# Three-stage audio tower on one core: the first stage (pooled attention) written anew, with scores as 32-row products of three head pairs in three PSUM banks, an unrolled program and a new order of steps on every engine

## The chip, the cores and the metric

One Trainium2 chip, one core of it. The metric is the device time of one execution in microseconds (us), the median of three runs. Engines are named as in the profile: PE (TensorE), DVE (VectorE), ACT (ScalarE), POOL (GpSimd), SP (the queue that issues most transfers).

## What is computed

64 batches of 256 tokens with 192 features go through three stages. The change is in the first alone: an attention with 12 heads of 16 features, whose 256 queries are pooled by a maximum to 64.

```python
qkv = x @ w_qkv.T + b_qkv                        # 256 tokens, 3 x 12 heads x 16
q = q.reshape(B, HEADS, num_windows, Q_STRIDE, WINDOW_SIZE, head_dim).max(axis=3)   # 64 queries
attn = softmax(einsum('bhwqd,bhwkd->bhwqk', q * scale, k))
o = einsum('bhwqk,bhwkd->bhwqd', attn, v)
h = o.reshape(...) @ w_proj.T + b_proj
h = h + attention_with_relative_bias(layernorm(h))      # second stage
h = h + mixture_of_16_experts(layernorm(h))             # third stage
```

## The kernel before

`audio_tower` (L1790) runs `pool_attention` (L163), `local_attention`, `experts` and `combine` one behind the other, each in a block that all engines leave before the next begins. This text is about `pool_attention`.

Its unit is a **tile** of two batches, 512 tokens; there are NT = 32 tiles. Features stand in two groups g of 96 partitions, 6 heads each; two neighbouring heads make a **pair** of 32 features, so a group has three pairs and a tile has six pairs for each batch b. The steps of a tile are these:

- SP loads x (`load`, L254). ACT rounds it to fp32r (`round_x`, L423, L424), POOL and DVE make the low parts (L600, L481).
- PE projects q and k, five matmuls for each of two groups (`project_qk`, L300), and v for four blocks of 128 tokens (`project_v`, L315 to L319), through two PSUM banks p_psA. DVE pools q out of PSUM (`pool_q`, L489) and writes it into `qpad` (`pad_q`, L502): for each pair a 96-row stationary operand in which all heads but the two of the pair are zeroed by `qmask`, so 3 x 128 columns for a group and batch. ACT copies k (`copy_k`, L442), DVE v (`copy_v`, L556, L559).
- PE makes the scores (`score`, L332): for each b and each u of three, two matmuls of 96 x 128 by 256 keys into the bank p_psS number u. DVE takes the row maxima (`row_max`, L512), ACT the exponentials (`exps`, L431), DVE inverts the sums (`invert`, L519), POOL scales the probabilities (`normalise`, L611).
- PE transposes them (`transpose_p`, L347) through two banks p_psT; ACT copies four of six out (`copy_pT`, L450), DVE two (L526). PE weighs v with them (`weigh`, L367) in products that have 32 columns of the array each, at psO[i * PC:(i + 1) * PC], i being the pair's place in its group. DVE selects heads in two steps (`select_heads`, L534, L537), PE projects out (`project_out`, L379), DVE adds the bias into `hall` (`copy_out`, L545).

A float32 matmul is two records in the trace, a transpose and an fp32r matmul one each. In `weigh` the six pairs j stand at i = 0, 1, 2, 0, 1, 2; each has two float32 matmuls, four records. So one call `weigh(k, b, u)` has four records at one place and four at the next.

The order of the work is written by hand: each engine has a `body(i)` that names its steps for the tiles i - 2 to i + 2, and `sweep` (L66) runs it over the tiles, with the middle ones in a hardware loop of two bodies, whose semaphore counts are computed in registers. PE's body has six score steps for one tile, with other work between them, and `weigh` in three runs of 16, 24 and 8 records.

After the loop ACT rounds the expert biases (L470), POOL makes their low part (L626) and stores both (L629); that ends the block. The second stage's first rows are L781 and L1060. Its own score step (L839) has this form, which the trace therefore holds too:

```python
for g in range(G):
    for i in range(PG):
        pair = slice(i * PC, (i + 1) * PC)
        mm = nc.tensor.matmul(psS[i][:, g, :], qpad[pair, n % 2, g, b, :, :]..., kr[pair, n % 2, g, b, :], start=True, stop=True)
```

with 192 moving columns and three banks.

Of the kernel before, what the change touches and what calls it, by code (L numbers as in the profile page):

```python
# [4 lines left out]
F32 = mybir.dt.float32  # L5
# [9 lines left out]
Q = 64  # L15
# [147 lines left out]
def pool_attention(nc, hall, table, rows, biases, ident, hmask, qmask, lw, a):  # L163


    with ExitStack() as c:
# [16 lines left out]
        qmax = sb("p_qmax", [GC, G, 2, Q])  # L183
        qpad = sb("p_qpad", [GC, 2, G, 2, PG * 2 * Q])
# [13 lines left out]
        ringA = [ps(f"p_psA{n}", [128, 512]) for n in range(2)]  # L198
        scores = [ps(f"p_psS{n}", [128, 2, N]) for n in range(3)]
        ringT = [ps(f"p_psT{n}", [128, 4, 128]) for n in range(2)]  # L200
# [12 lines left out]
        s_vp = sem("p_v_part_done")  # L213
        s_wh = sem("p_wqk_high_done")
        s_wl = sem("p_wqk_low_done")
        s_xh = sem("p_x_high_done")
        s_xal = sem("p_xA_low_done")
        s_xbl = sem("p_xB_low_done")
        s_x = [sem(f"p_x_in{n}") for n in range(2)]
        s_qk = sem("p_qk_mm")  # L220
        s_v = sem("p_v_mm")
# [3 lines left out]
        s_vsb = sem("p_v_done")  # L225
        s_s = sem("p_scores_mm")
        s_mx = sem("p_max_done")
        s_exp = sem("p_exp_done")
# [3 lines left out]
        s_ta = sem("p_pT_by_act")  # L232
        s_tv = sem("p_pT_by_dve")
        s_pv = sem("p_pv_mm")
        s_osel = sem("p_osel_half")
# [6 lines left out]
        loads = ((bqk[:, :], a["bqk"]), (qmask[:, :, :], a["qmask"]), (wv[:, 0, :], a["wqkvT"][0:128, 2 * D:]),  # L242
                 (wv[0:64, 1, :], a["wqkvT"][128:D, 2 * D:]), (wv[64:128, 1, :], a["wqkvT"][128:D, 2 * D:]), (bv[:, :], a["bv"]), (ident[:, :], a["ident"]),
                 (hmask[:, :], a["hmask"]), (wproj[:, :, :], a["wprojT"]), (bproj[:, :], a["bproj"]))
        W_ALL = 16 * len(loads)

        with nc.Block() as block:

            @block.sync
            def _(sp):  # L250
# [3 lines left out]
                def load(k):  # L254
                    if not k.on(NT):
                        return
                    wait(sp, s_xal, k.n - 1)
                    wait(sp, s_xbl, k.n - 1)
                    cols = bass.ds(k.n * TOK, TOK)
                    for dst, src in ((x[:, k.par, 0, :], a["xT"][0:128, cols]),  # L260
                                     (x[0:64, k.par, 1, :], a["xT"][128:D, cols]),
                                     (x[64:128, k.par, 1, :], a["xT"][128:D, cols])):
                        sp.dma_start(dst, src).then_inc(s_x[k.par], 16)

                load(At(0))
# [3 lines left out]
                sweep(sp, NT, lambda k: load(k + 1), lead=0, lag=0)  # L269
# [9 lines left out]
            def _(pe):  # L279
                pe.wait_ge(s_wl, 1)  # L280

                def project_qk(k, which):

                    if not k.on(NT):
                        return
                    if which == 0:
                        pe.wait_ge(s_xh, 2 * k.n + 2)
                        pe.wait_ge(s_xal, k.n + 1)
                        pe.wait_ge(s_xbl, k.n + 1)
                    for g in range(G):  # L290
                        n = 2 * which + g
                        if n < 2:
                            wait(pe, s_vsb, 4 * k.n + n - 1)
                        else:
                            pe.wait_ge(s_qmax, 2 * k.n + g + 1)
                        w = slice(which * D + g * GC, which * D + (g + 1) * GC)
                        parts = ((wqkh[:, 0, w], xah), (wqkh[:, 0, w], xal), (wqkl[:, 0, w], xah),
                                 (wqkh[:, 1, w], xbs), (wqkl[:, 1, w], xbs))
                        for q, (lhsT, rhs) in enumerate(parts):
                            last = nc.tensor.matmul(ringA[n % 2][0:GC, :], lhsT, rhs[:, k.par, :],  # L300
                                                    start=q == 0, stop=q == len(parts) - 1)
                        last.then_inc(s_qk, 1)

                def project_v(k, t):

                    if not k.on(NT):
                        return
                    if k.c == 0 and t == 0:
                        pe.wait_ge(s_wvl, 1)
                    if t < 2:  # L310
                        pe.wait_ge(s_kT, 2 * k.n + t + 1)
                    else:
                        pe.wait_ge(s_vsb, 4 * k.n + t - 1)
                    tok = slice(t * 128, (t + 1) * 128)
                    nc.tensor.matmul(ringA[t % 2][:, 0:2 * D], xah[:, k.par, tok], wvs[:, 0, :, :],  # L315
                                     start=True, stop=False)
                    nc.tensor.matmul(ringA[t % 2][:, 0:D], xal[:, k.par, tok], wvs[:, 0, 0, :],
                                     start=False, stop=False)
                    nc.tensor.matmul(ringA[t % 2][:, 0:2 * D], xbs[:, k.par, tok], wvs[:, 1, :, :],  # L319
                                     start=False, stop=True).then_inc(s_v, 1)  # L320

                def score(k, b, u):
                    if not k.on(NT):
                        return
                    if b == 0 and u == 0:
                        pe.wait_ge(s_qpad, 4 * k.n + 4)
                        pe.wait_ge(s_kT, 2 * k.n + 2)

                    wait(pe, s_exp, 12 * k.n + 6 * (b - 1) + 2 * u + 2)
# [7 lines left out]
                def transpose_p(k, b, u):  # L337
                    if not k.on(NT):
                        return
                    n = 3 * b + u  # L340

                    s, per, before = ((s_tv, 2, 0), (s_ta, 4, 0), (s_ta, 4, 1),
                                      (s_tv, 2, 1), (s_ta, 4, 2), (s_ta, 4, 3))[n]
                    wait(pe, s, per * k.n + before)
                    pe.wait_ge(s_p, 6 * k.n + n + 1)
                    for m in range(4):
                        last = nc.tensor.transpose(  # L347
                            ringT[n % 2][:, m, :],
                            p[:, b, 2 * u + m // 2, (m % 2) * 128:(m % 2 + 1) * 128], ident[:, :])
                    last.then_inc(s_t, 1)  # L350

                def weigh(k, b, u):

                    if not k.on(NT):
                        return
                    if b == 0 and u == 0:
                        wait(pe, s_h, k.n)
                    if u == 0:
# [1529 lines left out]
```

## Time and profile before

| | us |
|---|---|
| median of three runs | 1534.51 |
| the three runs | 1533.95, 1534.51, 1544.51 |
| the profiled execution: its time | 1536.55 |
| the profiled execution: its span, first to last instruction | 1534.7 |

The profiled execution is one run, looked at instruction by instruction; its own time is 1.85 us above its span and 2.04 us above the median. A row of a timeline gives the start in us from the span's first instruction, then the duration; for PE, consecutive matmuls overlap, so what a matmul costs its engine is read from start to start. Mean clock granted to TensorE: 0.883 of full.

### The profile page before, as it was taken

To read this page: it belongs to the slowest core of one execution; us is meant where nothing else is said; L and a number is where in the kernel's file an instruction comes from. 1 tells how busy PE (TensorE), PEld (TensorE's weight loads), DVE (VectorE), ACT (ScalarE), POOL (GpSimd) and SP (SyncE) were. 2 spreads that over 40 slices of the span, in tenths; PEclk is the share of its full clock that TensorE was granted. 3 is DMA by queue.
4 is the path that set the end of the run, shared out by engine and by line. 5 is a ranking of instruction groups with operands and counts; after the bars stand their busy time and mean duration, and the time that the engine had idled before them with its cause. 6 is when DMAs were issued, how large, how long until landed. Compare 5 with 4: busy or idle time off the path is not lost. (4 is left out here: it accounts for less than half of the span.)

```text
span 1534.7 us, 32327 instructions
## 1 busy us (share of the span) xinstructions
PE 1292.5 (84%) x9134; PEld 1064.5 (69%) x9135; DVE 1092.2 (71%) x3191; ACT 778.7 (51%) x2277; POOL 835.9 (54%) x1115
## 2 busy tenths in 40 slices
PE   6999999999999997997988898734788888888850
PEld 5888888888888886776866777623677676767640
DVE  5777777777777774567767767734777878888848
ACT  4555555555555554665655655513544444444420
POOL 3433444443334434255776767763467777777744
PEclk9999999999999998777787878755679999999975
DMA  3110000010000201545655555403522222222239
GB/s 96 33 29 27 27 27 27 27 40 28 27 27 27 72 10 44 124 90 110 123 104 105 105 110 112 107 12 110 168 85 84 85 81 85 84 86 84 84 96 363
DMA packets 150432, 121.53 MB, mean 79 GB/s; under 512 B 69813, under 2 KB 131959, under 8 KB 149320
## 3 DMA queue, kind: packets, MB, share of 16 engines
q1 hardware_dynamic: 132040, 87.16, 21.8%
q0 software_dynamic: 18320, 33.48, 7.3%
q8 instruction: 36, 0.59, 0.2%
q14 instruction: 36, 0.29, 0.1%
HBM read 73.73 MB, written 47.54 MB: 79 GB/s over the span
## 5 line engine op out<-in xcount | busy, mean ns | idle before, releaser
L431 ACT ACTIVATE p_p<-p_psS,p_negmax 128x256 f32<-128x256 f32 x384 | 178.0, 469 | 201.6 <-DVE p_negmax L512 201.5
L332 PE MATMUL p_psS<-p_kT,p_qpad 96*128 96x256 f32 x768 | 200.6, 383 | 0.0
L611 POOL TENSOR_SCALAR p_p<-p_p,p_inv 128x256 f32<-128x256 f32 x384 | 194.3, 523 | 0.0
L609 POOL TENSOR_TENSOR p_idle<-p_inv 128x1 f32<-128x1 f32 x64 | 12.4, 193 | 332.2 <-DVE p_inv L519 332.2
L1730 POOL DMA_INDIRECT expert_out<-e_y,e_target x144 | 146.9, 1020 | 85.0 <-ACT e_y L1583 57.5
L1722 POOL DMA_INDIRECT e_row<-token_rows,e_source x144 | 151.1, 1049 | 54.2 <-issue 31.9
L1500 PE MATMUL e_psF<-e_w,e_x_high 128*128 x432 | 144.7, 390 | 28.1 <-DVE e_x_low L1655 19.8
L1568 ACT ACTIVATE e_sig<-e_glu 128x192 f32<-128x192 f32 x144 | 52.4, 364 | 215.8 <-DVE e_glu L1663 213.0
L1337 POOL DMA_INDIRECT slot_table<-l_entry,l_sloti x128 | 142.5, 1113 | 35.1 <-issue 35.1
L332 PEld LDWEIGHTS p_psS<-p_kT,p_qpad 96*128 96x128 f32 x768 | 132.9, 190 | 16.6 <-issue 6.1
L512 DVE TENSOR_REDUCE p_negmax<-p_psS 128x2 f32<-128x512 f32 x192 | 129.2, 673 | 1.7 <-PE p_psS L332 1.7
L347 PE MATMUL p_psT<-ident,p_p 128*128 128x128 f32 x768 | 113.6, 277 | 2.0 <-ACT p_pT L450 1.9
L1500 PE MATMUL e_psY<-e_w,e_act_high 128*128 x432 | 105.1, 314 | 12.1 <-issue 6.0
L1500 PEld LDWEIGHTS e_psF<-e_w,e_x_high 128*128 128x128 f32 x432 | 76.2, 200 | 54.7 <-issue 54.4
L347 PEld LDWEIGHTS p_psT<-ident,p_p 128*128 128x128 f32 x768 | 88.4, 140 | 21.4 <-issue 12.5
L1500 PE MATMUL e_psF<-e_w,e_x_low 128*128 (+1 forms) x288 | 102.8, 357 | 0.0
L1500 PEld LDWEIGHTS e_psY<-e_w,e_act_high 128*128 128x128 f32 x432 | 76.6, 200 | 35.1 <-issue 35.0
L450 ACT ACTIVATE p_pT<-p_psT 128x512 f32<-128x512 f32 x128 | 76.4, 597 | 44.9 <-PE p_psT L347 42.7
L489 DVE TENSOR_REDUCE p_qmax<-p_psA 96x128 f32<-96x512 f32 x64 | 44.0, 687 | 76.8 <-PE p_psA L300 76.8
L975 ACT ACTIVATE l_sq<-l_psS 128x384 f32<-128x384 f32 x192 | 79.4, 485 | 26.7 <-PE l_psS L839 26.7
L1305 POOL TENSOR_TENSOR l_p<-l_z,l_inv 128x768 f32<-128x768 f32 x32 | 47.2, 1474 | 83.3 <-DVE l_inv L1123 83.0
L1689 DVE TENSOR_TENSOR e_act_low<-e_psA,e_act_high 128x128 fp32r<-128x128 f32 x144 | 42.0, 292 | 70.7 <-ACT e_act_high L1576 70.7
(184 smaller groups left out, 3685.4 us busy)
## 6 DMA issues: line engine op xcount, KB each, us to landing
rel_scratch<-l_sq SPq DMA_DIRECT2D x64, 384.0 KB, 5.8
l_bias<-rel_scratch SPq DMA_DIRECT2D x128, 96.0 KB
c_part<-expert_out SPq DMA_DIRECT2D x8, 1536.0 KB, 17.4
e_w_raw<-in_w SPq DMA_DIRECT2D x16, 576.0 KB, 3.8
p_x<-in_xT SPq DMA_DIRECT2D x32, 256.0 KB, 2.9
p_x<-in_xT SPq DMA_DIRECT2D x64, 128.0 KB, 2.9
token_rows<-l_row SPq DMA_DIRECT2D x32, 96.0 KB
out<-hall SPq DMA_DIRECT2D x8, 384.0 KB, 7.7
```

Of the source, the lines that this page charges most:

```text
L332: last = nc.tensor.matmul(scores[u][:, m, :], qpad[:, k.par, g, b, i * 128:(i + 1) * 128], kT[:, k.par, g, b * N:(b + 1) * N], start=True, ...
L347: last = nc.tensor.transpose(ringT[n % 2][:, m, :], p[:, b, 2 * u + m // 2, (m % 2) * 128:(m % 2 + 1) * 128], ident[:, :])
L431: nc.scalar.activation(p[:, b, j, :], scores[j // 2][:, j % 2, :], ACT.Exp, bias=negmax[:, b, j:j + 1], scale=1.0, accum_out=total[:, b, j ...
L450: nc.scalar.activation(pT[:, b, 4 * u:4 * u + 4, :], ringT[n % 2][:, :, :], ACT.Copy).then_inc(s_ta, 1)
L512: nc.vector.tensor_reduce(negmax[:, b, 2 * u:2 * u + 2], scores[u][:, :, :], AX.X, ALU.max, negate=True).then_inc(s_mx, 1)
L611: last = nc.gpsimd.tensor_scalar(p[:, b, j, :], p[:, b, j, :], inv[:, b, j:j + 1], 1.0, ALU.mult, ALU.mult)
L975: nc.scalar.activation(sq[:, n % 2, b, i::PG, :], psS[i][:, :, :], ACT.Copy).then_inc(s_sq, 1)
L1337: nc.gpsimd.indirect_dma_start(table[:, :], bass.IndirectOffsetOnAxis(sloti[:, n, j:j + 1], 0), lw.entry[:, n, j, :], None).then_inc(s_sc, 16)
L1500: last = nc.tensor.matmul(dst, lhsT, weights(m, k), start=q == 0, stop=q == len(parts) - 1)
L1568: nc.scalar.activation(sig[:, k.par, :], glu[:, k.par, :], ACT.Sigmoid, scale=ALPHA)\
L1722: nc.gpsimd.indirect_dma_start(x[:, k.ring, :], None, rows[:, :], bass.IndirectOffsetOnAxis(source[:, k.n:k.n + 1], 0))\
L1730: nc.gpsimd.indirect_dma_start(places[:, :], bass.IndirectOffsetOnAxis(target[:, k.n:k.n + 1], 0), y[:, k.ring, :], None).then_inc(s_sent[ ...
```

## The change

`pool_attention` is written anew. What it does to the work:

- **Scores.** `qpad` has 128 columns for each group and batch. A pair is addressed by its 32 partitions, `pair(u)`, and the three pairs of a group go to three banks in turn, group 0 and then group 1. So bank u now holds pair u of both groups (before: pairs 2u and 2u + 1). `pad_q` writes a third of what it wrote, with `hmask` in place of `qmask`, which is gone with its load.
- **Weighing.** One call for a batch, 24 records at a stretch: eight at place 0, eight at place 1, eight at place 2.
- **Selecting heads.** The first of its two steps moves from DVE to ACT (`select_first`).
- **Program.** `sweep` is gone; every engine's list is a Python loop over NT + 3 rounds, without registers. Each has a new order; a tile's output product comes three rounds after its projections. q and k are projected in four separate steps, v in the order 1, 3, 2, 0. Waits are added where unrolling allows exact counts (`row_max` on the previous tile's exponentials, `exps` on its transposes, and so on).
- The other stages and the loads of x are as before.

```diff
-        qpad = sb("p_qpad", [GC, 2, G, 2, PG * 2 * Q])
+        qpad = sb("p_qpad", [GC, 2, G, 2, 2, Q])
...
-                    for m in range(2):
-                        g, i = (2 * u + m) // PG, (2 * u + m) % PG
-                        last = nc.tensor.matmul(
-                            scores[u][:, m, :], qpad[:, k.par, g, b, i * 128:(i + 1) * 128],
-                            kT[:, k.par, g, b * N:(b + 1) * N], start=True, stop=True)
-                    last.then_inc(s_s, 1)
+                    for g in range(G):
+                        for u in range(3):
+                            if g == 0:
+                                wait(pe, s_ex, 6 * n + 3 * (b - 1) + u + 1)
+                            mm = nc.tensor.matmul(psS[u][:, g, :],
+                                                  qpad[pair(u), n % 2, g, b, :, :].rearrange("p h w -> p (h w)"),
+                                                  kT[pair(u), n % 2, g, b * N:(b + 1) * N], start=True, stop=True)
+                            if g == 1:
+                                mm.then_inc(s_s, 1)
...
-                    for j in (2 * u, 2 * u + 1):
-                        g, i = j // PG, j % PG
-                        for kt in range(2):
-                            last = nc.tensor.matmul(
-                                psO[i * PC:(i + 1) * PC, (2 * g + b) * 128:(2 * g + b + 1) * 128],
-                                v[:, k.par, 2 * b + kt, j * PC:(j + 1) * PC], pT[:, b, 2 * j + kt, :],
-                                start=kt == 0, stop=kt == 1)
+                    for u in range(3):
+                        done, per, nth = pT_by[3 * b + u]
+                        pe.wait_ge(done, per * n + nth)
+                        for g in range(G):
+                            for kt in range(2):
+                                last = nc.tensor.matmul(
+                                    psO[pair(u), (2 * g + b) * 128:(2 * g + b + 1) * 128],
+                                    v[:, n % 2, 2 * b + kt, g * GC + u * PC:g * GC + (u + 1) * PC],
+                                    pT[:, b, 4 * u + 2 * g + kt, :], start=kt == 0, stop=kt == 1)
...
+                for c in range(NT + 3):
+                    transpose_p(c - 2, 0, 2)
+                    project_q(c, 1)
+                    project_out(c - 3)
+                    transpose_p(c - 2, 1, 0)
+                    project_q(c, 0)
+                    transpose_p(c - 2, 1, 1)
+                    weigh(c - 2, 0)
+                    score(c - 1, 1)
+                    transpose_p(c - 2, 1, 2)
+                    project_v(c, 1)
+                    project_k(c, 0)
+                    weigh(c - 2, 1)
+                    project_v(c, 3)
+                    project_v(c, 2)
+                    transpose_p(c - 1, 0, 0)
+                    project_k(c, 1)
+                    transpose_p(c - 1, 0, 1)
+                    project_v(c, 0)
+                    score(c, 0)
...
+                def select_first(n):
+                    if not here(n):
+                        return
+                    act.wait_ge(s_pv, 2 * n + 2)
+                    wait(act, s_oT, n)
+                    nc.scalar.activation(osel[:, :, :],
+                                         psO[0:GC, :].rearrange("p (m h w) -> p m h w", h=2, w=Q)[:, :, 0, :],
+                                         ACT.Identity, scale=hmask[:, 0:1]).then_inc(s_os, 1)
...
+                    copy_pT(c - 3, 1, 2)
+                    round_xb(c)
+                    exps(c - 2, 1, 0)
+                    copy_k(c - 1, 0)
+                    exps(c - 2, 1, 1)
+                    exps(c - 2, 1, 2)
+                    copy_pT(c - 2, 0, 0)
+                    select_first(c - 3)
+                    copy_k(c - 1, 1)
...
                     for b in range(2):
-                        nc.vector.scalar_tensor_tensor(
-                            out=qpad[:, k.par, g, b, :].rearrange("p (m w) -> p m w", w=Q),
-                            in0=qmax[:, g, b, :].unsqueeze(1).broadcast_to([GC, 2 * PG, Q]),
-                            scalar=bqk[:, g:g + 1], in1=qmask[:, :, :],
-                            op0=ALU.add, op1=ALU.mult).then_inc(s_qpad, 1)
+                        last = nc.vector.scalar_tensor_tensor(
+                            out=qpad[:, n % 2, g, b, :, :],
+                            in0=qmax[:, n % 2, g, b, :].unsqueeze(1).broadcast_to([GC, 2, Q]),
+                            scalar=bqk[:, g:g + 1], in1=hmask[:, 2:4].unsqueeze(2).broadcast_to([GC, 2, Q]),
+                            op0=ALU.add, op1=ALU.mult)
+                    last.then_inc(s_qpad, 1)
```

PE before, inside the loop body, from the step `score(i, 1, 0)` on (psS0 to psS2 are the three score banks, psO the bank of the weighed values; x8 counts matmuls):

```order
L332 MATMUL p_psS0<-p_kT,p_qpad 128x256 x2
L367 MATMUL p_psO<-p_pT,p_v 32x128 x8
L361 REGISTER_ALU
L367 MATMUL p_psO<-p_pT,p_v 32x128 x4
L63 REGISTER_ALU
L332 MATMUL p_psS1<-p_kT,p_qpad 128x256 x2
L315 MATMUL p_psA0<-p_wv_high_low,p_xA_high 128x384
L317 MATMUL p_psA0<-p_wv_high_low,p_xA_low 128x192
L319 MATMUL p_psA0<-p_wv_high_low,p_xB_high_low 128x384
L367 MATMUL p_psO<-p_pT,p_v 32x128 x4
```

PE after the change, the same place of a middle round, from `weigh(c - 2, 0)` on:

```order
L383 MATMUL p_psO<-p_pT,p_v 32x128 x12
L351 MATMUL p_psS0<-p_kT,p_qpad 128x256
L351 MATMUL p_psS1<-p_kT,p_qpad 128x256
L351 MATMUL p_psS2<-p_kT,p_qpad 128x256
L351 MATMUL p_psS0<-p_kT,p_qpad 128x256
L351 MATMUL p_psS1<-p_kT,p_qpad 128x256
L351 MATMUL p_psS2<-p_kT,p_qpad 128x256
L365 MATMUL p_psT1<-ident,p_p 128x128 x4
L333 MATMUL p_psA1<-p_wv_high_low,p_xA_high 128x384
```

The two matmuls in a row to one bank have become six that change the bank each time, and the 12 weighing matmuls of a batch stand together.

ACT before, the end of the loop body (the copies of k, the exponentials of the second batch, the copies of transposed probabilities):

```order
L442 ACTIVATE p_kT<-p_psA1,p_bqk 96x512
L429 REGISTER_ALU
L431 ACTIVATE p_p,p_total<-p_psS0,p_negmax 128x256 x2
L429 REGISTER_ALU
L431 ACTIVATE p_p,p_total<-p_psS1,p_negmax 128x256 x2
L429 REGISTER_ALU
L431 ACTIVATE p_p,p_total<-p_psS2,p_negmax 128x256 x2
L449 REGISTER_ALU
L450 ACTIVATE p_pT<-p_psT0 128x512 x2
```

ACT after the change, the end of a round:

```order
L465 ACTIVATE p_pT<-p_psT1 128x512
L434 ACTIVATE p_xB_high_low<-p_x 128x512
L444 ACTIVATE p_p,p_total<-p_psS0,p_negmax 128x256 x2
L457 ACTIVATE p_kT<-p_psA0,p_bqk 96x512
L444 ACTIVATE p_p,p_total<-p_psS1,p_negmax 128x256 x2
L444 ACTIVATE p_p,p_total<-p_psS2,p_negmax 128x256 x2
L465 ACTIVATE p_pT<-p_psT0 128x512
L473 ACTIVATE p_osel<-p_psO,hmask 96x256
L457 ACTIVATE p_kT<-p_psA1,p_bqk 96x512
```

The second copy of k (bank psA1) stood ahead of the second batch's exponentials and now stands last, behind the new step on p_osel.

## Rows read from the trace of the kernel before

**Rows 1.** The page: busy tenths and granted clock in 40 slices of 38.4 us.

```profile
PE   6999999999999997997988898734788888888850
PEclk9999999999999998777787878755679999999975
```

**Rows 2.** Busy us in a stretch: length, PE, PEld, DVE, ACT, POOL, clock, DMA.

```profile
370.00:550.00 180.00, 180.00 (x1320) 146.82 (x1315) 132.04 (x280) 103.20 (x321) 76.49 (x150) 1.00 0.13 38
```

**Rows 3.** Waits from 200 to 360 us: us in total, times, longest.

```profile
ACT p_p L431 <- DVE p_negmax L512: 56.6, 36, 2.6
...
PEld p_psO L367 <- ACT p_pT L450: 3.0, 9, 0.3
```

**Rows 4.** Timeline of PE over one tile: start, duration, what.

```profile
239.47 0.39 PE L300 MATMUL p_psA<-p_xA_high,p_wqk_high 128*96 128x512 f32 x1
...
241.78 1.03 PE L347 MATMUL p_psT<-ident,p_p 128*128 128x128 f32 x8
242.65 1.03 PE L332 MATMUL p_psS<-p_kT,p_qpad 96*128 96x256 f32 x4
243.61 1.10 PE L367 MATMUL p_psO<-p_pT,p_v 128*32 128x128 f32 x24
244.65 1.13 PE L332 MATMUL p_psS<-p_kT,p_qpad 96*128 96x256 f32 x4
...
246.17 0.64 PE L367 MATMUL p_psO<-p_pT,p_v 128*32 128x128 f32 x8
246.73 0.66 PE L347 MATMUL p_psT<-ident,p_p 128*128 128x128 f32 x4
247.23 1.03 PE L332 MATMUL p_psS<-p_kT,p_qpad 96*128 96x256 f32 x4
...
248.56 1.03 PE L332 MATMUL p_psS<-p_kT,p_qpad 96*128 96x256 f32 x4
...
252.84 1.06 PE L367 MATMUL p_psO<-p_pT,p_v 128*32 128x128 f32 x16
253.83 0.66 PE L347 MATMUL p_psT<-ident,p_p 128*128 128x128 f32 x4
...
257.50 0.39 PE L300 MATMUL p_psA<-p_xA_high,p_wqk_high 128*96 128x512 f32 x1
```

**Rows 5.** Timeline of PE: eight score records together.

```profile
28.48 1.89 PE L332 MATMUL p_psS<-p_kT,p_qpad 96*128 96x256 f32 x8
```

**Rows 6.** Timeline of PE in the second stage: its 32-row scores and their neighbours.

```profile
640.19 0.49 PE L883 MATMUL l_psO<-l_wo,l_oT 96*128 96x192 f32 x2
640.61 0.93 PE L839 MATMUL l_psS<-l_k_rel,l_qpad 32*128 32x192 f32 x12
641.47 0.44 PE L851 MATMUL l_psT<-ident,l_p 128*128 128x128 f32 x2
```

**Rows 7.** Groups by line and shape, 200 to 360 us: busy, mean ns, idle before.

```profile
L502 DVE SCALAR_TENSOR_TENSOR p_qpad<-p_qmax,p_bqk,qmask 96x384 f32<-96x384 f32 x36 | 22.7, 670 | 0.0
...
L534 DVE TENSOR_SCALAR p_osel<-p_psO,hmask 96x256 f32<-96x256 f32 x9 | 4.3, 479 | 6.5 <-PE p_psO L367 6.5
```

**Rows 8.** Timeline of ACT: durations of its steps.

```profile
241.45 0.46 ACT L431 ACTIVATE p_p<-p_psS,p_negmax 128x256 f32<-128x256 f32 x1
...
241.90 0.67 ACT L442 ACTIVATE p_kT<-p_psA,p_bqk 96x512 f32<-96x512 f32 x1
...
254.53 0.60 ACT L450 ACTIVATE p_pT<-p_psT 128x512 f32<-128x512 f32 x1
255.02 0.62 ACT L423 ACTIVATE p_xA_high<-p_x 128x512 fp32r<-128x512 f32 x1
```

**Rows 9.** Timeline: the stage's first matmul, ACT's bias rounding, the next stage's start.

```profile
10.17 0.71 PE L300 MATMUL p_psA<-p_xA_high,p_wqk_high 128*96 128x512 f32 x1 [10.17 <-POOL p_xA_low L600]
...
592.64 0.67 ACT L470 ACTIVATE p_expert_bias_high_low<-p_expert_bias 16x576 fp32r<-16x576 f32 x1
...
598.18 0.33 SPq L781 DMA_DIRECT2D e_upto<-in_upto  x1
```

More of the change, by code:

```diff
@@ L374, in project_out, with project @@
-                def project_out(k):
-                    if not k.on(NT):
-                        return
-                    pe.wait_ge(s_oT, k.n + 1)
+                def project(bank, n, w, done):
+                    parts = ((wqkh[:, 0, w], xah), (wqkh[:, 0, w], xal), (wqkl[:, 0, w], xah),
+                             (wqkh[:, 1, w], xbs), (wqkl[:, 1, w], xbs))
+                    for m, (lhsT, rhs) in enumerate(parts):
+                        last = nc.tensor.matmul(psA[bank][0:GC, :], lhsT, rhs[:, n % 2, :],
+                                                start=m == 0, stop=m == len(parts) - 1)
+                    last.then_inc(done, 1)
@@ new lines, in transpose_p @@
+                def transpose_p(n, b, u):
+                    if not here(n):
+                        return
+                    m = 3 * b + u
+                    evicted, per, nth = pT_by[(m - 2) % 6]
+                    wait(pe, evicted, per * (n - 1 if m < 2 else n) + nth)
+                    pe.wait_ge(s_p, 6 * n + 3 * b + u + 1)
+                    for q in range(4):
+                        last = nc.tensor.transpose(psT[m % 2][:, q, :],
+                                                   p[:, b, 2 * u + q // 2, (q % 2) * 128:(q % 2 + 1) * 128],
+                                                   ident[:, :])
+                    last.then_inc(s_t, 1)
@@ new lines, in weigh @@
+                def weigh(n, b):
+                    if not here(n):
+                        return
+                    if b == 0:
+                        wait(pe, s_h, n)
+                    for t in (2 * b, 2 * b + 1):
+                        pe.wait_ge(s_v, 4 * n + nth_v[t])
+                    for u in range(3):
[7 more added lines that the diff above has]
+                                    pT[:, b, 4 * u + 2 * g + kt, :], start=kt == 0, stop=kt == 1)
+                    last.then_inc(s_pv, 1)
@@ L378, in project_out @@
+                def project_out(n):
+                    if not here(n):
+                        return
+                    pe.wait_ge(s_oT, n + 1)
                     for g in range(G):
@@ L435, in copy_k, with round_xb @@
-                def copy_k(k, g):
-                    if not k.on(NT):
-                        return
-                    if k.c == 0 and g == 0:
+                    act.wait_ge(s_x[n % 2], 48 * (n // 2 + 1))
+                    wait(act, s_vm, 4 * (n - 1))
+                    nc.scalar.activation(xah[:, n % 2, :], x[:, n % 2, 0, :], ACT.Copy).then_inc(s_xa, 1)
+                def round_xb(n):
+                    if not here(n):
+                        return
+                    nc.scalar.activation(xbs[:, n % 2, :], x[:, n % 2, 1, :], ACT.Copy).then_inc(s_xb, 1)
@@ new lines, in exps @@
+                def exps(n, b, u):
+                    if not here(n):
+                        return
+                    act.wait_ge(s_mx, 6 * n + 3 * b + u + 1)
+                    wait(act, s_t, 6 * (n - 1) + 3 * b + u + 1)
+                    wait(act, s_inv, 2 * (n - 1) + b + 1)
+                    for g in range(G):
+                        j = 2 * u + g
+                        last = nc.scalar.activation(p[:, b, j, :], psS[u][:, g, :], ACT.Exp,
+                                                    bias=negmax[:, b, j:j + 1], scale=1.0,
+                                                    accum_out=total[:, b, j:j + 1])
+                    last.then_inc(s_ex, 1)
```

448 lines of the change are left out of this document (198 added, 250 removed).

## The prediction

> **What bounds the kernel now.** I read the page's slices first. In the first 15 of 40 slices, the first stage, PE is busy nine tenths or more at the full granted clock of 2.4 GHz [rows 1]; the clock falls only later, in stages that the change leaves alone. A stretch of 180 us in the middle of the stage confirms it: PE 180.00, DVE 132.04, ACT 103.20, POOL 76.49, clock 1.00 [rows 2]. A busy PE need not be a limit, since matmul ends are modelled, so the waits come next: ACT waits for DVE's maxima and those for PE, while of PE's own waits the longest kind is 3.0 us in 160 [rows 3]. PE's timeline settles it. The same matmul stands at 239.47 and at 257.50, so a tile takes 18.03 us [rows 4], and PE's steps follow one another with no hole. 32 tiles make 577.0 us; from the first matmul at 10.17 to the next stage at 598.18 [rows 9] it is 588.0, so run-in and tail cost 11.0 us. The question is PE's time for a tile after the change, and whether the others let PE run as densely.
>
> **Scores, removed.** Eight records take 1.89 us where four take 1.03 [rows 4, 5], so a record of 256 columns costs 0.215. A tile has 24: 5.16 us. Check: 247.23 to 248.56 is one score step and one v block, 1.33 us, which leaves a plausible 0.47 for v.
>
> **Scores, added.** Again 24 records in two blocks of 12, but on 32 rows each, in three row groups and three banks. The second stage shows this form with 192 columns: 12 records begin at 640.61 and the next step at 641.47, 0.86 us in all [rows 6]. Twelve full-height records at 0.215 would be 2.58, so the row groups do run side by side. Each group has four records in line; 64 more columns in each are 0.215 x 64/256 = 0.054, so 0.22 more: 1.08. Going in costs about 0.09 (the records at 640.19 are 0.16 apart, so they end at about 640.52). A block is then 1.17, two are 2.34. Bounds: 0.86 each if nothing scales, 2.58 each if nothing overlaps. I take 1.17, since only the column count differs. Saved: 2.8 us a tile.
>
> **Weighing.** Before there are three blocks, next start minus start: x24 1.04, x8 0.56, x16 0.99 [rows 4]. Going in costs 0.10 (242.65 plus 4 x 0.215 is 243.51, the block starts at 243.61) and going out delays the next step by 0.10 or 0.06 (first row 1.13 for 1.03, 0.66 for 0.60 as the x8 of 1.03 implies). Sum 1.24 + 0.72 + 1.15 = 3.1. After: two x24 blocks. In the old x24 the order is 4, 4, 4, 4, 4, 4 over three places, and 24 records take 1.04 where eight transposes, with as many moving columns each, take 0.87 (241.78 to 242.65): three places work at once. The new order is 8, 8, 8. If PE looks ahead over 16 records as well, a block stays 1.24, and 2.5 replaces 3.1: 0.6 saved. This is the least sure term and a rival below.
>
> PE's dense tile is then 18.03 - 2.8 - 0.6 = 14.6 us. Projections, transposes and the output product keep their counts; the number of changes between full and split array is about the same.
>
> **The other engines.** DVE has 132.04/180 x 18.03 = 13.2 us a tile, ACT 10.3, POOL 7.7 [rows 2]. The padding of q is four instructions of 0.63 us busy [rows 7] at a third of the width: it saves between 0 and 1.7; I take 1.1, nearest to width. The moved head selection takes 0.48 from DVE and adds it to ACT [rows 7]. So DVE 11.6 (bounds 11.0 to 12.8), ACT 10.8, all under 14.6. Their work hides behind PE's if the order lets it. I laid one round out step by step. The tight place is ACT's end of a round. From the moment PE ends `transpose_p(c - 2, 1, 2)`, ACT does one pT copy 0.60, one rounding 0.62, three pairs of exponentials 6 x 0.45 (241.45 to 241.90), two copies of k 0.67, one more pT copy 0.60 and the moved 0.48: 6.3 us, and `score(c, 0)` waits for its last copy [rows 7, 8]. PE needs for the steps between (two k and three v projections' worth, one weighing, two transposes) about 5 x 0.23 x 2 + 3 x 0.47 + 1.24 + 2 x 0.43 = 5.8 us. With 0.2 us for the two hand-overs ACT comes 0 to 0.7 us late, less because its steps overlap by about 0.1 each (254.53 plus 0.60 is past the next start, 255.02). I put 0.15 us of waiting on a tile: 14.75. Elsewhere the slack is over 0.3 us; score(c - 1, 1) follows the exponentials of b = 0 by more than 1 us.
>
> Added waits sit on things long done (a tile earlier). Should one bite, what is queued behind it is the rest of that engine's round. The removed register arithmetic stood under a busy PE and is worth nothing. x is loaded two tiles ahead in both programs, and SP issues the second stage's weights several tiles before it in both; hidden. That cover gone, PE would wait once for a landing.
>
> **Run-in and tail.** A tile stays one round longer in the pipeline, and the first tile's v now waits for the low part of the weights ahead of k. On the other side the last three rounds carry little. In the tail, ACT's bias rounding stood at 592.64, straight behind its last pT copy, and the next stage began 5.5 us later [rows 9]; now it stands behind ACT's head selection, which waits for the last weighing, 1 us later. I take 17 us for 11 (bounds 11 to 27).
>
> **Sum.** Against the profiled execution's 1536.55: 32 x (14.75 - 18.03) = -105.0, run-in and tail +6, so 1437.6. That execution is 2.0 above the median, so 1435.5 in the median's terms; I say 1436. Own range: PE dense and no longer run-in 1424; 15.3 us a tile and 27 us outside 1463.
>
> **Rival 1, the look-ahead fails (weighing in line).** Place: PE's blocks of 24. For it: no row shows PE running past 16 records of other places; the x8, x24 order needs 8. Against: nothing shows a limit either. If the places follow strictly, a block is 24 x 0.109 = 2.6 instead of 0.87, 1.75 more, 3.5 us a tile, 112 us: 1548, slower than before. Half a look-ahead gives 1492. It turns to slower when the 24 records of a block take more than 2.4 us.
> The Trainium skill, "TensorE: Matmul & The Clock Gate", Part 3, says that matmuls start and end strictly in program order; by that rule this rival would be the forecast. But the x8 row, four records at one place and four at the next, takes 0.64 where eight in line would take as long as the 1.03 of eight transposes [rows 4], so here the trace disagrees with it at a depth of four.
>
> **Rival 2, the evacuating engines bound.** DVE would need 80% of the time in a fixed order, and each late step passes to the next engine. For it: the ACT chain above, and one score block feeds all three banks at once, so the exponentials come in bunches. Against: the layout finds slack elsewhere. At 1 us more a tile 1468, at 2 us 1500.
> The Trainium skill, "TensorEngine Tiling (Array Packing)", Performance Considerations, warns of just this: tiling speeds the products, not the emptying of PSUM. Here DVE's 13.2 of 18.03 leaves 4.8 us, more than the 3.4 that PE loses.
>
> **Rival 3, the change does not do what it says.** If 32-row score records ran in line, PE keeps 5.16 us for them: 14.75 + 2.8 = 17.6, 1526. Rows 6 speak against it.
>
> **Chances.** Forecast 0.77; rival 2 0.12; rival 1 0.08, half of it with half a look-ahead; rival 3 0.01; faster than 1424 0.02. The range 1418 to 1478 holds the forecast and the milder half of rival 2. A measurement of this kernel can tell about 1% from no change. Faster by over 1% (below 1519): 0.93. Within 1% (rival 1 in full at 1548 is 0.9% up, rival 3 is 0.6% down): 0.05. Slower by over 1%: 0.02, rival 1 with waits on top.
>
> **What would show it.** Right: a tile at about 14.75 us from start to start of one matmul; 12-record score blocks of 1.1 to 1.2 us; 24-record weighing blocks of 1.04; PE at full clock and still the busiest; ACT's second k copy ending just as `score(c, 0)` could start; DVE near 80%; the next stage's first row at about 499. Wrong: weighing blocks near 2.8 us (rival 1), PE rows released by DVE or ACT for more than 0.5 us a tile (rival 2), score blocks of 2.6 us (rival 3), or a different time after the first stage, which I take to be unchanged.

## The result, and the profile after

The changed kernel takes 1486.16 us (median of four runs, 1484.2 to 1488.65) against 1534.23 us of the kernel before: a ratio of 0.968, 95% interval 0.963 to 0.973. It is faster, by half of what was forecast: -48 us where -98 was predicted, and outside the predicted range. The profiled execution took 1484.2 us, its span is 1482.4, the granted clock 0.879 of full.

The stretch from 190 to 370 us: length, then busy us (and records) of PE, PEld, DVE, ACT and POOL, clock, DMA share, GB/s:

```profile
190.00:370.00 180.00, 180.00 (x1446) 142.76 (x1443) 129.81 (x296) 114.83 (x363) 82.79 (x164) 1.00 0.12 34
```

PE is the bound as before [rows 1, 2]: 180.00 of 180 us at the full clock, DVE busy for 72%. So no rival that takes the bound away from PE has come true. The waits from 200 to 360 us (us in total, times, longest) say the same:

```profile
POOL p_idle L637 <- DVE p_inv L545: 84.0, 19, 4.7
ACT p_pT L465 <- PE p_psT L365: 52.9, 29, 2.8
...
PEld p_psO L383 <- DVE p_v L583: 3.9, 10, 0.4
...
PEld p_psS L351 <- ACT p_kT L457: 1.9, 10, 0.2
```

ACT waits for PE, and what PE waits for is 3.9 and 1.9 us in 160, about as much as before [rows 3]. The loss must lie inside PE's own work. PE's timeline over one tile (start, duration, what):

```profile
240.34 1.14 PE L351 MATMUL p_psS<-p_kT,p_qpad 32*128 32x256 f32 x12
241.41 0.66 PE L365 MATMUL p_psT<-ident,p_p 128*128 128x128 f32 x4
...
243.62 2.00 PE L383 MATMUL p_psO<-p_pT,p_v 128*32 128x128 f32 x24
245.54 0.45 PE L333 MATMUL p_psA<-p_wv_high_low,p_xA_high 128*128 128x384 f32 x1
...
254.84 1.99 PE L383 MATMUL p_psO<-p_pT,p_v 128*32 128x128 f32 x24
256.77 1.14 PE L351 MATMUL p_psS<-p_kT,p_qpad 32*128 32x256 f32 x12
```

Read from start to start, the same block of scores stands at 240.34 and 256.77, so a tile is 16.43 us (before 18.03 [rows 4]; forecast 14.75). A score block is 241.41 - 240.34 = 1.07. But 24 weighing records take 245.54 - 243.62 = 1.92 and 256.77 - 254.84 = 1.93, where the 24 records of before took 1.04 [rows 4]. That is 0.88 more in each of two blocks, and 1.77 us (unrounded) more in each of 32 tiles: 56.6 us.

Inside the second of these blocks, in four stretches of L383 on PE (busy, records that touch the stretch, clock, DMA share, GB/s):

```profile
254.80:255.27 0.47, 0.43 (x4) 1.00 0.00 0
255.27:255.74 0.47, 0.47 (x10) 1.00 0.00 0
255.74:256.20 0.46, 0.46 (x12) 1.00 0.00 0
256.20:256.67 0.47, 0.47 (x8) 1.00 0.00 0
```

The first stretch holds four records alone, the two in the middle 10 and 12 (counting each record that crosses a border twice), the last 8. Four records in line take 4 x 0.109 = 0.44 us. Read with the program's order, the three places never all worked at once: place 0 worked alone, then two places together, twice, then place 2 alone.

The stage's ends, from timelines of the three engines (in brackets the idle time ahead and what ended it):

```profile
9.61 0.71 PE L294 MATMUL p_psA<-p_xA_high,p_wqk_high 128*96 128x512 f32 x1 [9.61 <-DVE p_xB_high_low L504]
...
546.99 0.67 ACT L494 ACTIVATE p_expert_bias_high_low<-p_expert_bias 16x576 fp32r<-16x576 f32 x1
...
552.53 0.34 SPq L807 DMA_DIRECT2D e_upto<-in_upto  x1
```

The stage lasts 552.53 - 9.61 = 542.9 us (before 588.0 [rows 9]); 32 x 16.43 = 525.8, so 17.1 lie outside. The stage gives 45.1 of the 52.35 us between the two profiled executions, a start 0.6 earlier gives that much again, and the rest, 6.7, lies behind the stage, in code that was not changed.

### The profile page after: what moved, and what is told of

It reads as the page before. It is cut to its first block and busy times, and to the rows that moved or that the text cites. A ratio compares the mean times of both kernels' runs of the same rounds, so it can differ in the third digit from the quotient of the medians.

```text
span 1482.4 us, 31739 instructions
## 1 busy us (share of the span) xinstructions
PE 1241.8 (84%) x9134; PEld 1012.6 (68%) x9135; DVE 1047.7 (71%) x3159; ACT 784.4 (53%) x2309; POOL 832.9 (56%) x1115
## 5 line engine op out<-in xcount | busy, mean ns | idle before, releaser
L639 POOL TENSOR_SCALAR p_p<-p_p,p_inv 128x256 f32<-128x256 f32 x384 | 190.6, 515 | 0.0
L537 DVE TENSOR_REDUCE p_negmax<-p_psS 128x2 f32<-128x512 f32 x192 | 123.0, 683 | 39.9 <-PE p_psS L351 39.7
L383 PE MATMUL p_psO<-p_pT,p_v 128*32 128x128 f32 x1536 | 127.6, 276 | 0.1
L383 PEld LDWEIGHTS p_psO<-p_pT,p_v 128*32 128x32 f32 x1536 | 110.5, 109 | 17.6 <-DVE p_v L583 11.8
L365 PE MATMUL p_psT<-ident,p_p 128*128 128x128 f32 x768 | 118.2, 277 | 1.0 <-ACT p_pT L465 1.0
L1517 PE MATMUL e_psX<-ident,e_row 128*128 128x128 f32 x288 | 59.9, 291 | 37.6 <-DVE e_x_low L1681 29.4
```

The source lines that it names most:

```text
L365: last = nc.tensor.transpose(psT[m % 2][:, q, :], p[:, b, 2 * u + q // 2, (q % 2) * 128:(q % 2 + 1) * 128], ident[:, :])
L383: last = nc.tensor.matmul(psO[pair(u), (2 * g + b) * 128:(2 * g + b + 1) * 128], v[:, n % 2, 2 * b + kt, g * GC + u * PC:g * GC + (u + 1) ...
L537: nc.vector.tensor_reduce(negmax[:, b, 2 * u:2 * u + 2], psS[u][:, :, :], AX.X, ALU.max, negate=True).then_inc(s_mx, 1)
L639: last = nc.gpsimd.tensor_scalar(p[:, b, j, :], p[:, b, j, :], inv[:, b, j:j + 1], 1.0, ALU.mult, ALU.mult)
L1517: last = nc.tensor.transpose(psX[k.par][:, m * 128:(m + 1) * 128], x[:, k.ring, m * 128:(m + 1) * 128], ident[:, :])
```

## The experiments

Each kernel below is the changed kernel with the edit shown. Tile and block times are from start to start in the profiled execution; they repeat within 0.03 us and carry the verdicts. Kernels e1 to e4 ran on one chip, beside one set of runs of the kernel before (median 1536.12), e5 to e8 on another chip beside another set (1529.05). So whole times of the two groups are 7 us apart before any edit counts.

**e1: runs of four.** The order of the weighing alone: four records at place 0, four at 1, four at 2, and again.

```diff
-                    for u in range(3):
-                        done, per, nth = pT_by[3 * b + u]
-                        pe.wait_ge(done, per * n + nth)
-                        for g in range(G):
+                    for g in range(G):
+                        for u in range(3):
+                            if g == 0:
+                                done, per, nth = pT_by[3 * b + u]
+                                pe.wait_ge(done, per * n + nth)
```

> The changed kernel with the weighing of a batch in the order of places 0, 1, 2, 0, 1, 2, four records each, in place of eight, eight, eight. Theory Q (PE keeps about four records waiting for each place of the array; a fifth stops the issue of everything behind it until there is room): a block of 24 from its first record to the next step falls from 1.92 to about 1.04 us, a tile from 16.43 to about 14.7, the whole from 1486 to about 1430. Theory W (a semaphore wait inside the block stops the look-ahead, the order does not): the waits stand at records 1, 5 and 9, so the block stays above 1.5 us and the whole above 1465. Theory E (ACT and DVE take over as soon as PE is faster): the block falls to 1.04, but a tile stays above 15.5 us and PE's rows show releases by DVE or ACT; the whole above 1455.

Measured: 1435.81 us (1429.84 to 1436.86, four runs), ratio 0.934, interval 0.930 to 0.938. Its PE timeline, and two stretches of the first of these weighing blocks (L384 on PE):

```profile
240.63 1.14 PE L351 MATMUL p_psS<-p_kT,p_qpad 32*128 32x256 f32 x12
...
246.12 1.10 PE L384 MATMUL p_psO<-p_pT,p_v 128*32 128x128 f32 x24
247.16 1.14 PE L351 MATMUL p_psS<-p_kT,p_qpad 32*128 32x256 f32 x12
...
255.26 1.14 PE L351 MATMUL p_psS<-p_kT,p_qpad 32*128 32x256 f32 x12
```

```profile
246.10:246.60 0.50, 0.48 (x14) 1.00 0.00 0
246.60:247.10 0.50, 0.50 (x18) 1.00 0.00 0
```

A block is 1.04 again, with 14 records in its first 0.50 us where the changed kernel had 4 in 0.47, and a tile is 255.26 - 240.63 = 14.63. Same instructions, same bank, same waits: the order alone cost 1.80 us a tile. How can order cost that? A reading that fits: PE has room for about four records at each place, the one that runs among them. The fifth finds no room and holds up the issue of everything behind it, the other places' records too.

A rival is one limit for the whole array: PE has at most so many records under way, whatever their places. If room is for nine, the blocks get as long as measured, in runs of eight and in runs of four. But then place 1's first record, the ninth, would start beside place 0's first, and the changed kernel's first stretch holds four records alone. If room is for five, place 1 starts where the trace has it, but then e1's block would be 12 records in line instead of 8, by estimate 1.04 + 4 x 0.109 = 1.48 us, and 1.04 was measured. Room by place fits both.

**e2: the waits ahead.** The order 8, 8, 8 of the changed kernel, but all three waits on the copies of the transposed probabilities stand ahead of the first record, so that no wait lies inside a block.

```diff
                     for u in range(3):
                         done, per, nth = pT_by[3 * b + u]
                         pe.wait_ge(done, per * n + nth)
+                    for u in range(3):
                         for g in range(G):
```

> The changed kernel with its own order of eight, eight, eight records, but all three waits for transposed probabilities ahead of the first record. Theory Q: nothing changes, block 1.92 us, tile 16.4, whole about 1486. Theory W: the block falls to about 1.04, the whole to about 1430.

Measured: 1491.35 us (one run), and in the timeline of PE a block is as long as before the edit; a tile is 256.97 - 240.55 = 16.42.

```profile
243.83 1.99 PE L384 MATMUL p_psO<-p_pT,p_v 128*32 128x128 f32 x24
```

So it is not the waits inside the block.

**e3: runs of six.** As e2, with six records at each place and then two at each.

```diff
-                    for u in range(3):
-                        for g in range(G):
-                            for kt in range(2):
+                    for some in (((0, 0), (0, 1), (1, 0)), ((1, 1),)):
+                        for u in range(3):
+                            for g, kt in some:
```

> All waits ahead, order of six records at places 0, 1, 2 and then two at each. Theory Q: place 1 can begin two records after place 0 (0.24 us instead of 0.47), place 2 as much later, so the block is about 1.04 + 0.44 = 1.5 us, a tile about 15.6, the whole about 1459. Theory W: 1.04 and 1430, as without waits inside. A theory in which PE may not look past any second place in order (strict program order): 24 x 0.109 = 2.6 us, which the changed kernel's 1.92 already speaks against.

Measured: 1465.19 us (one run). PE's timeline:

```profile
242.37 1.56 PE L384 MATMUL p_psO<-p_pT,p_v 128*32 128x128 f32 x24
243.85 1.14 PE L351 MATMUL p_psS<-p_kT,p_qpad 32*128 32x256 f32 x12
...
257.90 1.56 PE L384 MATMUL p_psO<-p_pT,p_v 128*32 128x128 f32 x24
```

The block is 1.48, the tile 257.90 - 242.37 = 15.53; expected were 1.5 and 15.6. This run checks the depth between the two orders seen so far. At 0.109 us a record in line, a run of r records, with room for four at a place, holds up the next place by (r - 4) x 0.109, and there are two changes to a new place: 1.04 + 2 x 2 x 0.109 = 1.48 for six, 1.04 + 2 x 4 x 0.109 = 1.91 for eight (measured 1.92).

**e5: runs of two.** As e3, but the place changes after every two records, that is after every matmul.

```diff
-                        for g in range(G):
-                            for kt in range(2):
+                    for some in (((0, 0),), ((0, 1),), ((1, 0),), ((1, 1),)):
+                        for u in range(3):
+                            for g, kt in some:
```

> Weighing in runs of two records (one float32 matmul) at each place in turn. Theory Q (four records kept for each place): no more to win under a run of four, block 1.04 us, whole about 1436. Rival: shorter runs start the places sooner still or cost a change of place each, and the block differs by more than 0.1 us.

Measured: 1427.99 us (one run). PE's timeline:

```profile
245.05 1.07 PE L384 MATMUL p_psO<-p_pT,p_v 128*32 128x128 f32 x24
246.05 1.14 PE L351 MATMUL p_psS<-p_kT,p_qpad 32*128 32x256 f32 x12
```

The block is 1.00, the tile 14.59 (239.56 to 254.15): 0.04 a block less than runs of four. From four down, the run's length hardly counts.

**e6: the scores in runs of four.** e1, with the two groups' products to one bank next to each other: four score records at one row group in a row.

```diff
-                    for g in range(G):
-                        for u in range(3):
+                    for u in range(3):
+                        for g in range(G):
```

> On top of runs of four in the weighing: scores bank by bank, so four records at each group of 32 rows in a row, where the changed kernel has two. Theory Q, if it holds for row groups as for column places: block stays 1.07 us, whole about 1436. If row groups have no look-ahead of four, the block grows to between 1.5 and 2.6 us and the whole to 1460 to 1530.

Measured: 1417.67 us (one run). PE's timeline:

```profile
240.44 1.15 PE L351 MATMUL p_psS<-p_kT,p_qpad 32*128 32x256 f32 x12
...
255.10 1.15 PE L351 MATMUL p_psS<-p_kT,p_qpad 32*128 32x256 f32 x12
```

The tile is 14.66, 0.03 more than in e1, and the block's row 1.15 long where it was 1.14. Row groups, too, take four records in a row at almost no cost. The whole time is 18 us lower than e1's although the tile is not; that difference lies in the second stage (last section), and the two ran on different chips.

**e4: the old scores.** The changed kernel with scores on 96 padded rows, `qmask` and the wide padding back; everything else new.

```diff
-                                                  qpad[pair(u), n % 2, g, b, :, :].rearrange("p h w -> p (h w)"),
-                                                  kT[pair(u), n % 2, g, b * N:(b + 1) * N], start=True, stop=True)
+                                                  qpad[:, n % 2, g, b, u * 128:(u + 1) * 128],
+                                                  kT[:, n % 2, g, b * N:(b + 1) * N], start=True, stop=True)
```

> The changed kernel, but scores as 96-row products with the padded operand of three times 128 columns and its mask, in the new banks and the new order. If the score term was sized right: a score block takes 12 x 0.215 = 2.58 in place of 1.07 us, a tile 16.43 + 3.0 = 19.4, DVE 1.1 us more a tile behind it; the whole 1486 + 32 x 3.0 = 1582. Rival: part of the gain is the new order or the unrolled program, and then the tile would stand below 19 us, the whole below 1570.

Measured: 1586.8 us (1580.41 to 1593.39, four runs), ratio 1.035, interval 1.030 to 1.039. PE's timeline:

```profile
239.87 1.99 PE L383 MATMUL p_psO<-p_pT,p_v 128*32 128x128 f32 x24
241.79 2.86 PE L351 MATMUL p_psS<-p_kT,p_qpad 96*128 96x256 f32 x12
...
259.37 1.99 PE L383 MATMUL p_psO<-p_pT,p_v 128*32 128x128 f32 x24
```

The tile is 259.37 - 239.87 = 19.50 (expected 19.4, and 1582 for the whole), 3.07 over the changed kernel's. Without the new scores the rewritten stage is slower than before: the order 8, 8, 8 loses more than the rest of the new order gains.

**e8: the old scores and runs of four.** e4 with e1's weighing. What is left of the change is the new order, the unrolled program, the head selection's move to ACT and two weighing blocks in place of three.

> The changed program with both parts that shorten PE's work for a tile put back: scores on 96 rows, weighing in runs of four. What is left of the change is the new order, the unrolled program and the two weighing blocks in place of three. From the other runs: 19.5 - 1.77 = 17.7 us a tile, run-in and tail as after, whole 1436 + 32 x 3.07 = 1534, no different from before. Rival (order and unrolling have a part of their own, either sign): away from 1534 by more than 12 us.

Measured: 1523.66 us (1517.14 to 1526.39, ten runs), ratio 0.996, interval 0.994 to 0.998, where 1534 was expected. PE's timeline:

```profile
241.37 2.86 PE L351 MATMUL p_psS<-p_kT,p_qpad 96*128 96x256 f32 x12
244.06 0.60 PE L365 MATMUL p_psT<-ident,p_p 128*128 128x128 f32 x4
...
259.10 2.86 PE L351 MATMUL p_psS<-p_kT,p_qpad 96*128 96x256 f32 x12
```

The tile is 17.73 (expected 17.7). That gives the account of a tile: 18.03 before; 17.73 with the new order in runs of four; 14.63 with the new scores as well (-3.10); 16.43 as the change was made, its weighing in runs of eight (+1.80). The whole time missed its number by 10, the tile did not. Seven of the 10 are the difference between the two chips' times of the kernel before; against that kernel on its own chip, e8 is 5.4 us faster. In e8's profile the first stage lasts 595.12 - 9.57 = 585.6 us, 2.4 less than before: the tiles gain 32 x 0.30 = 9.6, and run-in and tail take 7.2 of it back.

**e7: both ends shortened.** e1, with ACT's rounding of w_v moved from behind x's second rounding into its first wait, the rounding of the expert biases into round 4, and their low part and store into round 6.

```diff
-                        nc.scalar.activation(wvs[:, :, 0, :], wv[:, :, :], ACT.Copy).then_inc(s_wvh, 1)
...
+                    if c == 0:
+                        act.wait_ge(s_w, W_ALL)
+                        nc.scalar.activation(wvs[:, :, 0, :], wv[:, :, :], ACT.Copy).then_inc(s_wvh, 1)
...
+                    if c == 4:
+                        act.wait_ge(s_eb, 16)
+                        nc.scalar.activation(ebs[:, 0, :], eb[:, :], ACT.Copy).then_inc(s_ebh, 1)
```

> On top of runs of four: ACT rounds v's weights in the first round instead of the second, and the expert biases are rounded, halved and stored in rounds 4 to 6 instead of behind the last. If the run-in waits for v's weights and the tail for the biases, the first v product comes about 2 us sooner and the second stage begins about 3.5 us sooner after the last weighing: about 5 us, 1431. Rival: something else (the loads of weights, the last output product) stands just behind each, and less than 2 us comes of it.

Measured: 1420.17 us (1415.78 to 1422.32, five runs), ratio 0.929, interval 0.926 to 0.932. That interval touches e1's, 0.930 to 0.938, so the whole time alone does not set the two apart; the timelines do. The tile stays 14.63. From ACT's last head selection to the next stage's first row it takes 493.85 - 491.21 = 2.64 us; in e1 it takes 497.51 - 491.58 = 5.93. The tail is 3.3 shorter (expected 3.5). The beginning gained nothing where 2 was expected; from the timelines of ACT, DVE and PE:

```profile
10.99 0.52 ACT L488 ACTIVATE p_wv_high_low<-p_wv 128x384 fp32r<-128x384 f32 x1 [2.94 <-DMA p_bproj<-in_bproj]
...
15.19 1.62 DVE L592 TENSOR_TENSOR p_wv_high_low<-p_wv,p_wv_high_low 128x384 fp32r<-128x384 f32 x1
...
16.87 0.64 PE L333 MATMUL p_psA<-p_wv_high_low,p_xA_high 128*128 128x384 f32 x1 [2.96 <-DVE p_wv_high_low L592]
```

ACT's part stands 4.5 us earlier (15.47 in e1), but DVE's low part is behind the pooling and the padding in DVE's own list and starts only 0.8 earlier (16.01 in e1). There it runs beside a POOL operation from 15.06 and takes 1.62 us instead of 0.79 (last section). The first v product is at 16.87 (e1: 16.85).

## Why the prediction was right and wrong, by its own steps

**The step that failed is "Weighing".** It said: "If PE looks ahead over 16 records as well, a block stays 1.24, and 2.5 replaces 3.1: 0.6 saved." The 1.04 of the old x24 block was read rightly, and so was its order 4, 4, 4, 4, 4, 4; the error was to carry it over to 8, 8, 8. No row showed more than four records at one place ahead of another place's, and that was the very depth that mattered. A block became 1.92, and instead of 0.6 us saved a tile loses 1.2 there. What the runs showed in its place is room for about four records at a place: 1.04 us a block in runs of four, 1.48 in runs of six, 1.92 in runs of eight.

The account, in the terms of the sum (1437.6 forecast for the profiled execution, 1484.2 measured, +46.6): weighing 32 x 1.77 = +56.6; the rest of the tile, 14.66 for 14.75, -2.9; first matmul 0.6 earlier, -0.6; run-in and tail 17.1 for 17, +0.1; behind the stage -6.7, taken as unchanged. These add up to 46.5.

That the rest of the tile came out within 0.1 is partly luck, since misses cancel in it. The new scores saved 3.10 where 2.8 was forecast, and the 0.15 of waiting for ACT did not come; on the other side, new order and two weighing blocks, even in runs of four, saved 0.30 (e8) where 0.6 was forecast.

**Rival 1** was the right one, in its milder form: "Half a look-ahead gives 1492", with half of the rival's chance of 0.08. Its place was right and a look-ahead that fails was its mechanism, but "half" was not worked out from any row, and that the room is counted by place it did not say; that 1492 lies near 1486 is in part luck. Its chance was too low. The argument against it ("nothing shows a limit either") weighed absence of a row as if it were a row for the forecast. The rule that stood beside it, of the Trainium skill, "TensorE: Matmul & The Clock Gate", Part 3, is that matmuls start and end strictly in program order. By that rule a record can start beside the one ahead of it at the earliest, and only at a change of place: that leaves 22 steps in line for runs of eight and 19 for runs of four, by estimate 22 x 0.109 + 0.17 = 2.57 us and 2.24, the 0.17 being e1's 1.04 less eight steps. Measured are 1.92 and 1.04 us a block, so the trace disagrees with it also here.

**Scores.** Forecast 1.17 a block with the way in, measured 1.07 from its first record to the next step. The base of 1.08, scaled from the second stage's rows [rows 6], was right. The way in stands ahead of the block and comes once a tile, not twice, as the other score block follows a weighing block:

```profile
242.17 0.36 PE L337 MATMUL p_psA<-p_wv_high_low,p_xB_high_low 128*128 128x384 f32 x1
242.37 0.40 PE L294 MATMUL p_psA<-p_xA_high,p_wqk_high 128*96 128x512 f32 x1
...
249.06 0.36 PE L337 MATMUL p_psA<-p_wv_high_low,p_xB_high_low 128*128 128x384 f32 x1
```

From the last v product to the projection it is 0.20, and to the scores at 249.35 it is 0.29. Saved were 2.8 by forecast, 3.07 by e4 and 3.10 by e8 against e1. Most of the 0.3 is on the old side: 12 full-height records take 244.06 - 241.37 = 2.69 in e8, where 12 x 0.215 = 2.58 was taken. Rival 3 falls.

**Other engines.** DVE was forecast at 11.6 us a tile and took 129.81/180 x 16.43 = 11.85; ACT 10.8, took 10.5. The two steps that were costed, by shape from 190 to 370 us (times | busy us, mean ns | idle before):

```profile
L525 DVE SCALAR_TENSOR_TENSOR p_qpad<-p_qmax,p_bqk,hmask 96x128 f32<-96x128 f32 x44 | 16.1, 403 | 0.0
...
L473 ACT ACTIVATE p_osel<-p_psO,hmask 96x256 f32<-96x256 f32 x11 | 5.1, 463 | 0.0
```

The padding fell from 670 to 403 ns [rows 7]: four times 0.27 is 1.07 us, forecast 1.1. The head selection on ACT is 463 where 479 on DVE was taken. The tight place was found where it was expected, on ACT:

```profile
247.21 0.60 ACT L465 ACTIVATE p_pT<-p_psT 128x512 f32<-128x512 f32 x1 [0.70 <-PE p_psT L365]
...
248.56 0.69 ACT L457 ACTIVATE p_kT<-p_psA,p_bqk 96x512 f32<-96x512 f32 x1 [0.40 <-PE p_psA L294]
```

The last copy of k ends at 249.25 and the scores that need it start at 249.35. In the changed kernel ACT even idles ahead of this chain, since PE is slower than forecast. The harder test is e1, where PE has no such slack: its dense stretch from 190 to 370 us reads

```profile
190.00:370.00 180.00, 180.00 (x1630) 138.49 (x1628) 146.00 (x334) 128.76 (x410) 93.45 (x185) 1.00 0.13 37
```

DVE is busy for 81% (forecast "near 80%") and PE for all of it, in tiles of 14.63. Rival 2 falls there too.

**Run-in and tail.** 17.1 for 17, and the tail's mechanism was as told: ACT's bias rounding stands at 546.99 behind the head selection, and the next stage starts 5.5 us later; e7 takes 3.3 of it away.

**Taken as unchanged:** the time behind the stage. It was 6.7 us lower, though the instructions are the same. Why stays open (last section).

## What to carry to other kernels

When products share the array at several places, order them so that no place gets more than four fp32 records in a row. Here, on three column places with 128 moving columns, the same 24 records cost 1.04 us or 1.92, and no wait in the trace shows it, since PE counts as busy either way. Read how many records touch a short stretch inside the block; that tells overlap from a line. And where a forecast rests on a depth that no row shows, give the failure of it a chance of its own size, not that of a remote rival.

## What the runs showed of the hardware that was not expected

**A place's queue.** Records to different places of the array run side by side at no cost up to about four of a place in a row: 24 fp32 records of 128 columns over three places take 1.00, 1.04, 1.48 and 1.92 us in runs of two, four, six and eight. Each matmul here is two records, so whether the room is for four records or two matmuls stays open; with 256 columns on row groups, runs of four are free as well (e6). Longer runs on row groups were not tried.

**DVE beside POOL.** DVE's subtraction with two inputs from SBUF (128 x 384) takes 0.54 us in the kernel before, where POOL is idle, 0.79 in e1, where POOL's row covers the first 0.38, and 1.62 in e7, where it covers 1.21. The other one can be held up as well: in the kernel before, DVE's row of 0.69 starts 0.05 ahead of POOL's, and POOL's takes 1.77 where the same operation takes 1.27 in e1. POOL's spans are rough. The kernel before, then e1, then e7:

```profile
8.10 0.69 DVE L481 TENSOR_TENSOR p_xB_high_low<-p_x,p_xB_high_low 64x512 fp32r<-64x512 f32 x1 [8.10 <-ACT p_xB_high_low L424]
8.15 1.77 POOL L600 TENSOR_TENSOR p_xA_low<-p_x,p_xA_high 128x512 fp32r<-128x512 f32 x1 [1.09 <-ACT p_xB_high_low L424]
...
18.70 0.54 DVE L553 TENSOR_TENSOR p_wv_high_low<-p_wv,p_wv_high_low 128x384 fp32r<-128x384 f32 x1
```

```profile
15.12 1.27 POOL L629 TENSOR_TENSOR p_xA_low<-p_x,p_xA_high 128x512 fp32r<-128x512 f32 x1 [6.35 <-ACT p_xA_high L430]
...
16.01 0.79 DVE L589 TENSOR_TENSOR p_wv_high_low<-p_wv,p_wv_high_low 128x384 fp32r<-128x384 f32 x1 [1.24 <-ACT p_wv_high_low L455]
```

```profile
15.06 1.34 POOL L632 TENSOR_TENSOR p_xA_low<-p_x,p_xA_high 128x512 fp32r<-128x512 f32 x1 [6.19 <-ACT p_xA_high L430]
```

By the Trainium skill, "GPSIMD Engine Reference", section 8, the two engines share their SBUF interfaces and contend when DVE reads two inputs from SBUF; in these rows the trace agrees. Which operation POOL runs matters, though. Beside POOL's scaling of the probabilities DVE's 64 x 512 subtraction takes 0.72, hardly more than the 0.69 that it takes when it starts ahead of POOL's subtraction. In the changed kernel:

```profile
494.44 3.18 POOL L639 TENSOR_SCALAR p_p<-p_p,p_inv 128x256 f32<-128x256 f32 x6
...
496.09 0.72 DVE L504 TENSOR_TENSOR p_xB_high_low<-p_x,p_xB_high_low 64x512 fp32r<-64x512 f32 x1
```

**The second stage varies.** With the same instructions it took from 423 to 443 us in the profiled executions, while all that follows it stayed within 495.0 to 496.2. On the chip of e1 to e4 it took 433 to 443, on that of e5 to e8 423 to 435, so the chip may have a part in it. Three of them, from the stage's start to its end (busy PE, PEld, DVE, ACT, POOL, clock, DMA share, GB/s), first e1, then e6, then the changed kernel:

```profile
497.00:939.00 442.00, 352.64 (x2880) 297.32 (x2880) 291.50 (x929) 237.72 (x641) 264.14 (x327) 0.75 0.45 99
```

```profile
498.00:920.00 422.00, 333.12 (x2880) 279.71 (x2880) 296.79 (x929) 236.28 (x641) 271.80 (x326) 0.79 0.47 104
```

```profile
552.00:986.00 434.00, 352.68 (x2880) 297.76 (x2880) 290.35 (x929) 237.51 (x641) 267.27 (x326) 0.75 0.46 101
```

There are 2880 records of PE in each. Between e1 and e6 the mean granted clock goes from 0.75 to 0.79 and PE's busy time from 352.64 to 333.12, nearly as much as the stage's 20 us. But the changed kernel has e1's clock and busy time and is still 8 us shorter. So the clock does not account for all of it, and what sets the stage's length was not settled. A difference of less than 10 us or so between single runs of two kernels therefore says nothing here, and the parts of the first stage were told by the tile's period.
